# Forty-five unread products in TensorE's waits of the last two self-attention batches

### What is the reference?

```python
x = x + tanh(g_xattn) * xattn(layernorm(x), ctx)           # part a, per batch
h = layernorm(x); q, k, v = heads(h @ Wqkv); q, k = rope(q), rope(k)   # part b, per batch
x1 = x + softmax(causal(q @ k.T / sqrt(hd))) @ v @ Wproj
h2 = layernorm(x1)
gates = softmax(h2 @ Wgate); _, top = top_k(gates, 2)
pos = cumsum(mask(top)) * mask(top) - 1                    # slot of each row in its expert's queue
moe = sum over the two experts: gate * (gelu(queue @ W1 + b1) @ W2 + b2)
out = x + tanh(g_ffn) * (x1 + moe)
```

### Which lines change?

A helper for TensorE's list issues a given number of bfloat16 products of the ones matrix, 512 columns each, into one bank of part a, which has had its last reader by then. It is called eleven times, with 45 products in all, between the tasks of part b of the last two batches. The order of all other tasks is kept; the lines below the calls are only wrapped anew.

```diff
+            def keep_busy(n):
+
+                for c in range(2):
+                    a_max[c].wait(pe, LAST, 2)
+                for _ in range(n):
+                    nc.tensor.matmul(bank_a[0][:], ones_bf[:], ones_bf[:].unsqueeze(1).broadcast_to([P, HC, P]), start=True, stop=True)
...
-            positions(5); turn_b(6, 1, 1); turn_h(7); pv_b(6); output_b(6); project_qk(7); turn_h2(6); project_v(7)
-            logits(6); positions(6); scores_b(7, 0); scores_b(7, 1); turn_b(7, 0, 0); turn_b(7, 0, 1); turn_b(7, 1, 0)
-            turn_x(0); turn_b(7, 1, 1); hidden(0); turn_x(1); pv_b(7); turn_x(2); hidden(1); output_b(7)
+            keep_busy(5); positions(5); turn_b(6, 1, 1); turn_h(7); keep_busy(2); pv_b(6); keep_busy(3); output_b(6)
+            project_qk(7); keep_busy(7); turn_h2(6); keep_busy(2); project_v(7); keep_busy(3); logits(6); keep_busy(2)
+            positions(6); scores_b(7, 0); keep_busy(7); scores_b(7, 1); keep_busy(4); turn_b(7, 0, 0); keep_busy(5)
+            turn_b(7, 0, 1); keep_busy(5); turn_b(7, 1, 0); turn_x(0); turn_b(7, 1, 1); hidden(0); turn_x(1); pv_b(7)
+            turn_x(2); hidden(1); output_b(7); expert_out(0); turn_x(3); hidden(2); turn_x(4); hidden(3)
```

More of the change, by code:

```diff
@@ L1264, in _ @@
             turn_b(6, 0, 1); turn_b(6, 0, 0); turn_h2(5); output_a(7); project_v(6); logits(5); turn_b(6, 1, 0)
-            positions(5); turn_b(6, 1, 1); turn_h(7); pv_b(6); output_b(6); project_qk(7); turn_h2(6); project_v(7)
-            logits(6); positions(6); scores_b(7, 0); scores_b(7, 1); turn_b(7, 0, 0); turn_b(7, 0, 1); turn_b(7, 1, 0)
-            turn_x(0); turn_b(7, 1, 1); hidden(0); turn_x(1); pv_b(7); turn_x(2); hidden(1); output_b(7)
[L1268 to L1272, removed]
+            keep_busy(5); positions(5); turn_b(6, 1, 1); turn_h(7); keep_busy(2); pv_b(6); keep_busy(3); output_b(6)
[3 more added lines that the diff above has]
+            turn_x(2); hidden(1); output_b(7); expert_out(0); turn_x(3); hidden(2); turn_x(4); hidden(3)
+            expert_out(1); hidden(4); expert_out(2); turn_h2(7); turn_x(5); expert_out(3); turn_x(6); hidden(5)
+            turn_x(7); expert_out(4); logits(7); hidden(6); expert_out(5); hidden(7); expert_out(6); hidden_last(0)
+            expert_out(7); hidden_last(1); positions(7); out_last(0); hidden_last(2); out_last(1); hidden_last(3)
+            out_last(2); hidden_last(4); out_last(3); hidden_last(5); out_last(4); out_last(5); hidden_last(6)
+            hidden_last(7); out_last(6); out_last(7)
 def constants():
```

### What does the profiler show before the change?

The page is one execution under the profiler, slowest core; times in us unless marked ns, Lnnn a source line. Parts: engine busy times, 40 slices in busy tenths (PEclk is TensorE's granted clock), DMA queues, the critical chain, the costliest instruction groups (busy, mean ns, idle before and its releaser), DMA issues.

```text
span 257.2 us, 6509 instructions
## 1 busy us (share of the span) xinstructions
PE 230.0 (89%) x2001; PEld 182.7 (71%) x2001; DVE 163.8 (64%) x915; ACT 173.2 (67%) x677; POOL 155.9 (61%) x179
## 2 busy tenths in 40 slices
PE   7689989999999999999999999986655799999993
PEld 2558767887688688678768667654522589999983
DVE  1148767856897987887787697787346223341555
ACT  2277766997989799979798689767006662454542
POOL 4215855686647987577787878788675304487400
PEclk9999999999999999999999999999755589999998
DMA  6940000000099800000000000000004200111142
GB/s 177 331 152 4 1 3 0 4 0 4 41 299 394 351 6 4 3 1 1 13 10 4 4 10 13 1 1 23 21 22 111 75 3 10 33 41 43 53 132 82
DMA packets 12305, 15.95 MB, mean 62 GB/s; under 512 B 1296, under 2 KB 9232, under 8 KB 12144
## 3 DMA queue, kind: packets, MB, share of 16 engines
q1 hardware_dynamic: 10304, 12.02, 13.9%
q0 software_dynamic: 960, 1.98, 2.4%
q10 hardware_dynamic: 1008, 1.56, 2.1%
HBM read 10.94 MB, written 4.60 MB: 60 GB/s over the span
## 4 chain that ended last, share of the span: by engine, by line
PE 71%; DVE 9%; POOL 6%; issue 4%; DMA 4%; ACT 4%; SPq 1%; DVEq 0%; POOLq 0%; ACTq 0%
PE bank L1006 7%; PE bank L1189 6%; PE bank L975 6%; PE bank L1204 6%; PE bank L1077 5%; PE bank L1088 5%; PE bank L1063 5%; PE bank L946 5%; PE bank L903 5%; PE bank L1035 4%; DMA wv_sb<-in_Wv 4%; PE bank L922 3%; PE bank L1106 3%; ACT p_b L468 3%; PE bank L1129 3%
## 5 line engine op out<-in xcount | busy, mean ns | idle before, releaser
L468 ACT ACTIVATE p_b<-sm_b,nmax_b 128x128 f32<-128x128 f32 x128 | 49.7, 391 | 23.0 <-DVE nmax_b L586 19.8
L457 ACT ACTIVATE p_a<-sm_a,nmax_a 128x128 f32<-128x128 f32 x128 | 49.7, 393 | 6.9 <-DVE nmax_a L577 3.5
L319 POOL TENSOR_TENSOR p_a<-p_a,rec_a 128x512 f32<-128x512 f32 x32 | 33.1, 1041 | 18.4 <-DVE rec_a L593 18.4
L324 POOL TENSOR_TENSOR p_b<-p_b,rec_b 128x512 f32<-128x512 f32 x32 | 33.1, 1042 | 16.2 <-DVE rec_b L597 15.9
L577 DVE CUSTOM_DVE_ANT_0 sm_a<-bank,mask_all 128x128 f32<-128x128 f32 x128 | 29.0, 284 | 5.8 <-PE bank L975 5.3
L586 DVE CUSTOM_DVE_ANT_0 sm_b<-bank,causal_bf 128x128 f32<-128x128 f32 x128 | 28.9, 284 | 5.4 <-PE bank L1006 5.4
L605 DVE COPY pT_a<-bank 128x512 f32<-128x512 f32 x32 | 21.3, 684 | 4.9 <-PE bank L1035 3.8
L457 ACT ACTIVATION_READ_ACCUMULATOR p_a<-sm_a,nmax_a 128x1 f32 x128 | 24.4, 191 | 0.0
L468 ACT ACTIVATION_READ_ACCUMULATOR p_b<-sm_b,nmax_b 128x1 f32 x128 | 24.2, 189 | 0.0
L1063 PE MATMUL bank<-first_sb,p_b 128*128 128x128 f32 x128 | 20.7, 295 | 3.7 <-POOL p_b L324 3.7
L491 ACT ACTIVATE hid<-bank,small_sb 128x256 f32<-128x256 f32 x32 | 13.1, 472 | 14.9 <-PE bank L1189 10.0
(11 more groups left out here) (136 smaller groups left out, 519.5 us busy)
## 6 DMA issues: line engine op xcount, KB each, us to landing
w_sb<-in_W SPq DMA_DIRECT2D x8, 512.0 KB, 7.7
queue_in<-blank SPq DMA_DIRECT2D x1, 1032.0 KB, 4.3
xin<-queue_in SPq DMA_DIRECT2D x8, 129.0 KB, 3.0
results<-blank SPq DMA_DIRECT2D x1, 1024.0 KB, 8.4
wq_sb<-in_Wq ACTq DMA_DIRECT2D x2, 256.0 KB, 5.5
wk_sb<-in_Wk SPq DMA_DIRECT2D x2, 256.0 KB, 7.3
wv_sb<-in_Wv SPq DMA_DIRECT2D x1, 512.0 KB, 9.8
wo_sb<-in_Wo SPq DMA_DIRECT2D x1, 512.0 KB, 9.9
```

The source lines that it names most:

```text
L319: nc.gpsimd.tensor_tensor(p_a[:, c], p_a[:, c], rec_a[:, r, c, :].unsqueeze(2).broadcast_to([P, HC, P]), ALU.mult).then_inc(a_norm[c].sem, 1)
L324: nc.gpsimd.tensor_tensor(p_b[:, c], p_b[:, c], rec_b[:, r, c, :].unsqueeze(2).broadcast_to([P, HC, P]), ALU.mult).then_inc(b_norm[c].sem, 1)
L457: last = nc.scalar.activation(p_a[:, c, j, :], sm_a[:, r, c, j, :], ACT.Exp, scale=-1.0, bias=nmax_a[:, r, c, j:j + 1], accum_out=sum_a[:, ...
L468: last = nc.scalar.activation(p_b[:, c, j, :], sm_b[:, r, c, j, :], ACT.Exp, scale=-1.0, bias=nmax_b[:, r, c, j:j + 1], accum_out=sum_b[:, ...
```

### How fast was the old version?

| what | value |
|---|---|
| time, median of 3 runs | 260.74 us (257.34 to 261.93) |
| profiled execution: its time, its span | 259.22 us, 257.2 us |
| TensorE matmul busy | 230.0 us, 89% |
| VectorE, ScalarE, GpSimd busy | 163.8, 173.2, 155.9 us |
| mean granted TensorE clock | 0.95 |
| chain that ended last, by engine | TensorE 71%, VectorE 9%, GpSimd 6%, ScalarE 4% |

### Did it help?

Run time went down by 1.4%.

| | before | changed |
|---|---|---|
| median of six runs | 261.28 us (257.34 to 262.14) | 255.57 us (253.42 to 256.49) |
| profiled execution: time, span | 259.22 us, 257.2 us | 254.98 us, 253.1 us |
| mean granted clock of the profiled execution | 0.95 | 0.99 |

The ratio of the runs is 0.9859, with an interval of 0.9814 to 0.9904: faster, by 1.0 to 1.9%, which is within 2%. Some executions of a kernel are over 1.5% slower than its fastest one; every ratio here leaves them out and the medians do not, so the two can differ, and the ratio of these two medians is 0.978.

A forecast was written before the change was run, and what follows sets the result against it. The softmax chain of the last self-attention batches sets the pace, with TensorE's pieces at half clock. Savings sum to 6.3 us, less 0.6 for overfilled waits and late exponentials, 5.7: 260.74 - 5.7 = 255.0 us, range 252.6 to 259.0.

The forecast's parts named there:

- That the products would hold the clock: Last batches' softmax: the added products keep the clock full, so the chain saves 5.7 us; faster by over 2% had 0.55.
- The way to a longer time: Fillers do not hold the clock, cost 0.445 us each and overrun waits by up to 9 us: about 267 us; slower 0.07.
- That the products fit: Most groups fit their TensorE waits, at an estimated 0.22 us per product; seven take 1.6 us in a wait of 2.04.
- The price at half clock: Each product costs 0.445 us at half clock, read from ten warm-up products of the same shape that took 4.45 us.
- the value product: Value product of batch 6 on the chain: 1.86 to 1.01 us, saving 0.85.
- the output projection: Output projection on the chain: saves 0.3 us at full clock.
- The score pairs: Two score pairs on the chain: 2.08 to 1.13 us, about 0.95 each, together 1.9 us saved.
- The hidden products: First hidden products: 3.46 us for eight instructions against 1.73 later, less the part after 207.4 us, saving 1.5 us.
- Two turns of probabilities and a row turn: Turns on the softmax chain: two probability turns save 1.0 us and one row turn 0.2 us.
- its allowance: 0.6 us taken off the summed savings for overfilled waits and exponentials that will not start quite as early.
- the terms with the two overruns: Output projection 0.3 and logits 0.2 us saved; groups of three before them overfill waits by 0.1 to 0.2 each.

### Why was the prediction right?

The main cause: the unread products keep TensorE's clock at 2.4 GHz through the last two batches' softmax, where it had been at 1.2 GHz for 23.6 us, and TensorE's own pieces on the chain of waits save 5.38 us by it (29.28 to 23.90 us from batch 5's routing to the row turn behind the first hidden products). With the products cut to 8 columns, everything else the same, the clock fell again, that stretch took 29.27 us, and the time was that of the kernel before (ratio 0.9983, 0.9933 to 1.0033). The 23.6 us are these two stretches of the kernel before (length; busy time of TensorE, its weight loads, VectorE, ScalarE, GpSimd; granted clock; DMA):

```profile
180.30:183.60 3.30, 2.75 (x37) 2.32 (x31) 0.47 (x2) 0.00 (x0) 2.12 (x3) 0.50 0.13 40
187.10:207.40 20.30, 13.52 (x40) 8.03 (x41) 8.48 (x53) 10.48 (x40) 9.97 (x10) 0.50 0.25 67
```

- **The time.** Forecast was 255.0 us from 260.74, a gain of 5.7 us. Measured were 255.57 us and, in one pair of traces, 5.38 us in the stretch, which reach the end without loss: behind it both kernels take 49.5 us. That the medians differ by 5.71 us, almost the forecast gain, is in part luck: by the ratio, 0.986, the gain is 1.4%, some 3.7 us (2.5 to 4.9). So the verdict that had the larger chance, faster by over 2% (0.55), did not come, and the one with 0.38, within 2%, did. The clock also falls between some 10.5 and 18.4 us in some executions and not in others; the profiled execution of the changed kernel had that fall and entered the stretch 1.29 us later, and the prediction, drawn from one trace without it, had not foreseen it. How much of the difference between 5.38 and 3.7 us comes from the start, and how much from the stretch itself, whose first half took 10.75 to 11.90 us in three traces without the wide products, no run separates.
- **That the products would hold the clock.** Right: it is 1.00 in every stretch from 20 to 212 us. The way to a longer time, products at the half clock that overrun their waits, was seen when only the products in the softmax of batch 7 stayed: seven took 3.17 us in a wait of 2.04, the second score pair came 1.0 us later, and the runs showed no gain clear of their noise (ratio 0.9979, 0.9928 to 1.003). In the full change batch 6's groups, which begin before the fall, spare them this.
- **That the products fit.** Right: about 0.22 us each at full clock, seven in 1.69 us. The two groups of three overran their gaps by 0.22 and 0.21 us, where 0.1 to 0.2 had been reckoned. The price at half clock, 0.445 us each, had been read from ten products at the start, a stretch whose granted clock the trace gives as 1.00; the number holds all the same: the seven that took 3.17 us, 0.45 each, ran at a granted clock of 0.50.
- **The terms.** The gain, counted from where both kernels enter the stretch, grew as follows: 1.07 us at the row turn of batch 6, behind the value product (1.86 to 1.08) and the output projection; 1.52 at batch 6's routing; 2.47 at the second score pair; 3.38 at the exponentials behind it; still 3.39 at the last turn of probabilities; 5.38 behind the first hidden products. The score pairs were reckoned at 1.9 and gave 1.86; with that the second one is off the chain, which goes from the first pair's exponentials through GpSimd's scaling (194.11 us) and the first turn. The hidden products were reckoned at 1.5 and gave 1.5.
- **The term that was too large.** Two turns of probabilities and a row turn were reckoned at 1.2 us; they gave 0.46. In the chain of the kernel before all three stand one behind the other:

```profile
200.56 1.05 POOL p_b L324
201.61 0.14 issue
201.75 1.09 PE bank L1063 x4
202.84 0.43 PE bank L1174 x2
203.26 0.03 issue
203.29 1.09 PE bank L1063 x4
```

  At full clock the first turn and the row turn are done before GpSimd has scaled the last probabilities: the last turn waits 0.69 us for it, and the chain runs through GpSimd's scaling at 200.01 us instead. What the two before it save turns into that wait. The trace of the kernel before already had it: there too the last turn began 0.15 us behind the end of this scaling (203.29 and 203.14 us; 201.19 and 201.06 in the changed kernel), so the two pieces in front of it had nothing to give.

```profile
202.10 1.04 POOL L324 TENSOR_TENSOR p_b<-p_b,rec_b 128x512 f32<-128x512 f32 x1 [0.50 <-DVE rec_b L597]
```

  Without its allowance the prediction's sum was 6.3 us and 5.38 came, 0.92 less; 0.74 of it are these turns. The 0.6 us that the prediction took off for overrun waits and late exponentials thus covered most of a shortfall that arose elsewhere: the terms with the two overruns were short by only 0.18 us together, and the last exponentials started earlier by 0.91 us of the second score pair's 0.95.

The Trainium skill, page "TensorE: Matmul & The Clock Gate", section "🔬 Part 1: The HAM clock gate (the "warmup" mystery)", says that the throttled state is the default and that activity releases it. On the activity the traces agree, with the lower level when the products do almost no work (0.50) and the full one when they do (1.00). The Trainium skill, page "TensorE: Matmul & The Clock Gate", section "Terms", puts the cost at the throttled time times the lost share of the clock. By that the 23.6 us at half clock would be worth 11.8 us, an estimate by the Trainium skill; 5.38 us came back, less than half of it. TensorE was busy for only 16.27 of those 23.6 us, and not all of that lay on the chain.

What stays open: what the four groups in the softmax of batch 7 are worth in time, once batch 6's are there. One trace each gives 25.54 us without and 23.90 us with them in the stretch, but the runs of the two kernels were not taken side by side, and their ratios (0.9862 without, 0.9859 with) do not differ.

### What carries over to other kernels?

Look at the granted clock by stretch, not at its mean: a mean of 0.95 hid 23.6 us at half clock in a place where TensorE waits and yet stands on the chain. Work that nothing reads held the clock there, with groups that began before the fall and were cut to the waits at full clock; begun behind the fall they lifted it too, but cost twice as much each (0.45 us against 0.22), overran the first wait, and brought no gain clear of the noise. Reckon the gain piece by piece along the chain, and at each joint ask which other engine ends next: here two of TensorE's turns became faster and only waited longer for GpSimd.

### What did the runs show of the hardware that had not been expected?

- The clock fell near 180.3 us although TensorE's longest wait since 164 us was 1.29 us; it was busy for 0.88 us of 176 to 178 us and for 1.03 of the next two. With batch 6's products alone the clock held through a wait of 2.04 us and fell as the next one, of 1.15 us, began, near 194.85 us.
- Between 6 and 20 us the same instructions ran at full clock in two of the five profiled executions; in the other three the clock was at half from 10.5 to 12.7 us on, until 16.1 to 18.4 us. Those three entered the stretch at 179.68 to 180.67 us, the two at 177.12 and 178.39. The clock is not all of it: the two lie 1.27 us apart, after key products that began at 7.09 us in one and, behind a wait of 1.19 us for the weights' DMA, at 8.50 in the other. How much of the spread of the runs (253.42 to 256.49 us for the changed kernel) comes from the start is not shown.
